# Last chunk's keys straight from SBUF, the first shift turned by TensorE, low parts formed from PSUM

**Trace summary.** The page is one execution under the profiler, slowest core; times in us unless marked ns, Lnnn a source line. Parts: engine busy times, 40 slices in busy tenths (PEclk is TensorE's granted clock), DMA queues, the critical chain, the costliest instruction groups (busy, mean ns, idle before and its releaser), DMA issues.

```text
span 2005.4 us, 31471 instructions
## 1 busy us (share of the span) xinstructions
PE 1750.5 (87%) x11520; PEld 997.9 (50%) x11520; DVE 1450.5 (72%) x2617; ACT 1083.1 (54%) x1998; POOL 1179.5 (59%) x974
## 2 busy tenths in 40 slices
PE   5698869999899886999979977799997988599997
PEld 3576434444377543444447744344435764344443
DVE  4686777777478577777648857777766876787774
ACT  0586333656578432566648823266665863336564
POOL 0685354666768346566768723666676853546666
PEclk8898978999999897999989989899998989889999
DMA  4000043001110025101020003500111000430011
GB/s 126 1 2 1 18 158 85 17 11 39 53 33 2 1 72 167 30 9 48 1 85 2 2 1 117 140 12 17 41 34 52 2 2 0 171 89 16 12 37 43
DMA packets 55714, 87.56 MB, mean 44 GB/s; under 512 B 13188, under 2 KB 32004, under 8 KB 52868
## 3 DMA queue, kind: packets, MB, share of 16 engines
q1 hardware_dynamic: 55560, 85.54, 14.5%
HBM read 49.68 MB, written 35.70 MB: 43 GB/s over the span
## 4 chain that ended last, share of the span: by engine, by line
PE 65%; DVE 14%; ACT 10%; issue 4%; POOL 3%; DMA 2%; SPq 2%; POOLq 0%; ACTq 0%; DVEq 0%
PE PS L1175 12%; PE PS L1300 11%; PE PS L1288 9%; PE PS L1313 5%; PE PS L1069 5%; DVE MXP L861 4%; PE PS L1096 3%; PE PS L1077 3%; PE PS L1218 3%; PE PS L1106 3%; ACT HT L525 2%; ACT HTR L528 2%; PE PS L1245 2%; DVE QKS L911 2%; ACT PHIQ L563 2%
## 5 line engine op out<-in xcount | busy, mean ns | idle before, releaser
L498 POOL TENSOR_TENSOR TS<-PR 128x1024 f32<-128x1024 f32 (+1 forms) x256 | 573.1, 2239 | 336.7 <-ACT PR L664 336.7
L861 DVE TENSOR_REDUCE MXP<-PS 128x1 f32<-128x512 f32 x960 | 598.0, 680 | 202.7 <-PE PS L1175 199.3
L664 ACT ACTIVATE PR<-PS 128x512 f32<-128x512 f32 x960 | 504.8, 602 | 425.9 <-PE PS L1288 422.4
L1175 PE MATMUL PS<-KOP,QOP 96*128 96x512 f32 x960 | 422.8, 460 | 45.1 <-DMA KOP<-k_scr 34.2
L1288 PE MATMUL PS<-QOP,KOP 97*128 97x512 f32 x960 | 379.4, 409 | 18.1 <-ACT PR L664 12.7
L1175 PEld LDWEIGHTS PS<-KOP,QOP 96*128 96x128 f32 x960 | 190.7, 200 | 300.3 <-DVE MXP L861 174.7
L1300 PE MATMUL PS<-PR,V 128*32 128x512 f32 x1920 | 273.1, 606 | 0.0
L1288 PEld LDWEIGHTS PS<-QOP,KOP 97*128 97x128 f32 x960 | 181.3, 192 | 85.6 <-ACT PR L664 50.2
L445 POOL TENSOR_TENSOR RSTD<-VE,minus_half 128x4 f32<-128x4 f32 x32 | 33.9, 1060 | 237.6 <-DVE VE L758 237.6
L1313 PE MATMUL PS<-TS,ones 128*32 128x512 f32 x960 | 133.2, 593 | 5.4 <-POOL TS L498 5.4
L1069 PE MATMUL PS<-W1T,HTR 128*128 128x512 f32 x384 | 115.1, 438 | 21.2 <-POOL HTR L402 21.0
(11 more groups left out here) (144 smaller groups left out, 2691.0 us busy)
## 6 DMA issues: line engine op xcount, KB each, us to landing
KOP<-k_scr SPq DMA_DIRECT2D x84, 256.0 KB, 6.0
k_scr<-QKS SPq DMA_DIRECT2D x64, 256.0 KB, 2.8
QOP<-q_scr SPq DMA_DIRECT2D x180, 64.0 KB, 2.0
q_scr<-QKS SPq DMA_DIRECT2D x40, 256.0 KB, 2.8
X<-in_L_attn_x_dram SPq DMA_DIRECT2D x16, 512.0 KB, 4.8
out_dram<-X SPq DMA_DIRECT2D x16, 512.0 KB, 3.1
QOP<-MXT SPq DMA_DIRECT2D x240, 0.5 KB
KOP<-k_scr SPq DMA_DIRECT2D x48, 64.0 KB, 2.0
```

The costliest lines, as they stand in the source:

```text
L498: g.tensor_tensor(sums(k)[:, 0:len(stage)], pair[:, :, 0], pair[:, :, 1], ALU.add).then_inc(S["psum_t"], 1)
L664: a.activation(PR[:, k % 2, w, q], bank(score_bank(p, n, w, q)), ACT.Exp).then_inc(S["ex"], 1)
L861: v.tensor_reduce(MXP[:, u % 2, i, kc:kc + 1], bank(max_bank(p)), AX.X, ALU.max).then_inc(S["am_rd"], 1)
L1175: mm(bank(max_bank(p)), QOP[0:96, u % QS6, i * P:(i + 1) * P], KOP[0:96, h % KS6, kc * CH:(kc + 1) * CH], start=True, stop=True).then_inc( ...
```

**Timings so far.**

| what | us |
|---|---|
| median of three runs | 2008.32 (2004.5 to 2009.01) |
| the profiled execution, its time | 2007.16 |
| the profiled execution, its span | 2005.4 |
| TensorE matmul busy | 1750.5 (87%) |
| VectorE busy | 1450.5 (72%) |
| GpSimd busy | 1179.5 (59%) |
| ScalarE busy | 1083.1 (54%) |
| low parts, subtraction on VectorE | once per block, 13 blocks a batch |

**Computes.**

```python
h = _layernorm(x) * (1 + ca) + sa
x = x + ga * attn_ref(h, ...)              # favor+ features, per head
h = _layernorm(x) * (1 + cb) + sb
x = x + gb * ffn_ref(h, ...)
# in ffn_ref, for each expert e (512 tokens):
xm = xn[..., :d // 2**e]
q, k, v = xm @ q_w[:, :m].T + q_b, xm @ k_w[:, :m].T + k_b, xm @ v_w[:, :m].T + v_b
...
attn = softmax(einsum('bhqd,bhkd->bhqk', q, k) * scale)
out_e = einsum(attn_out[:, chunk, :m], o_w[:m, :m]) + o_b[:m]
```

**Modification.** The keys of head 0 of the last chunk are copied from QKS into KOP directly, before their store; their reload is dropped. The row of ones is loaded in the first chunk's turn. The shift of unit 0 is transposed by four matmuls against the identity into row 96 of a PSUM bank and copied by ScalarE, in place of VectorE's transposition and four transfers. Low parts are formed from PSUM (add bias, subtract high part), so that ScalarE no longer writes TMP; the scale of the queries is folded into their weights. TensorE waits for the low part before it reuses a bank, and in iteration 3 the third block comes behind the transposes of RB. The base sums of expert 0 move into slots 1, 3 and 5 of GpSimd, and VectorE waits for the base sums only in slot 9.

```diff
@@ SyncE
+                        if s == NC - 1 and t == 0:
+                            for r, half in ((0, 0), (32, 0), (64, 1)):
+                                sp.dma_start(KOP[r:r + DH, 0, e * CH:(e + 1) * CH].bitcast(F32),
+                                             QKS[0:DH, n % 3, half].bitcast(F32)).then_inc(S[f"kf{e}"], 16)
...
+                    if s < NC - 1:
+                        for r, half in ((0, 0), (32, 0), (64, 1)):
+                            sp.dma_start(KOP[r:r + DH, 0, e * CH:(e + 1) * CH].bitcast(F32),
+                                         k_scr[half, 0:DH, e * CH:(e + 1) * CH]).then_inc(S[f"kf{e}"], 16)
...
-                load_shift(0)
@@ GpSimd
+                for e in results[:-1]:
+                    for step in range(3):
+                        output_base(e, step)
...
+                    if k in (1, 3, 5):
+                        output_base(results[-1], k // 2)
@@ ScalarE
-                            a.activation(TMP[:, n % 2], bank(2 + n % 2), ACT.Identity, **kw).then_inc(S["q_tmp"], 1)
-                            a.activation(QKS[:, n % 3, 0], bank(2 + n % 2), ACT.Identity, **kw).then_inc(S["q_hi"], 1)
+                            a.activation(QKS[:, n % 3, 0], bank(2 + n % 2), ACT.Identity, bias=qk_bias(t)
+                                         ).then_inc(S["q_hi"], 1)
...
+                act.wait_ge(S["top_ps"], b + 1)
+                a.activation(QOP[96:97, 0, :], PS[96:97, 7, :], ACT.Copy).then_inc(S["top_sb"], 1)
@@ VectorE
+                            if u == 0:
+                                v.tensor_reduce(MXN[:, 0, 0:TPC], MXP[:, 0], AX.X, ALU.max, negate=True
+                                                ).then_inc(S["top"], 1)
+                                continue
...
-                            v.tensor_tensor(QKS[:, n % 3, 1], TMP[:, n % 2], QKS[:, n % 3, 0].bitcast(F32),
-                                            ALU.subtract).then_inc(S["q_lo"], 1)
+                            v.scalar_tensor_tensor(QKS[:, n % 3, 1], bank(2 + n % 2), qk_bias(t),
+                                                   QKS[:, n % 3, 0].bitcast(F32), ALU.add, ALU.subtract
+                                                   ).then_inc(S["q_lo"], 1)
...
-                dve.wait_ge(S["base"], NC * (b + 1))
                 for k in range(SLOTS):
+                    if k == STEPS + 1:
+                        dve.wait_ge(S["base"], NC * (b + 1))
@@ TensorE
+                def second_qk(some, ks):
+                    for n, t in some:
+                        j, w = t % 2, (1 if t < 2 else 0)
+                        if n >= 2:
+                            pe.wait_ge(S["q_lo"], NQ * b + n - 1)
...
+                        second_qk(blocks(s)[:2], ks)
+                        if it >= NC:
+                            second_qk(blocks(s)[2:], ks)
...
                     if it >= 3:
+                        if it < NC:
+                            second_qk(blocks(s)[2:], ks)
...
-                maxima((NC - 1) * EARLY, LOOK)
+                maxima(INSIDE, MAXU + 3)
+                pe.wait_ge(S["top"], b + 1)
+                for i in range(TPC):
+                    last = mm(PS[96:97, 7, i * P:(i + 1) * P], MXN[:, 0, i:i + 1], ident[:], start=True, stop=True,
+                              tile_position=(0, 96))
+                last.then_inc(S["top_ps"], 1)
+                maxima(MAXU + 3, LOOK)
```

More of the change, by code:

```diff
@@ L83, in adaln_block @@
     SHN = [len(range(i, NU, QS6)) for i in range(QS6)]
+    SHD = [len(range(i or QS6, NU, QS6)) for i in range(QS6)]
     LOOK, EARLY = 24, 4
@@ L183, in adaln_block @@
         XNT = sb("XNT", [P, KD, CH])
-        TMP = sb("TMP", [P, 2, CH])
         QKS = sb("QKS", [P, 3, 2, CH], F32R)
+        XSQ = sb("XSQ", [P, 2, NH * NM])
         TS1 = sb("TS1", [P, 2, 2, CH])
@@ L199, in adaln_block @@
         MT = sb("MT", [P, 2, CH])
-        XSQ = sb("XSQ", [P, 2, NH * NM])
         PS = ctx.enter_context(nc.psum_tensor("PS", [P, 8, CH], F32))
@@ L217, in adaln_block @@
                    den den_sb num num_sb denT rec rb rT mt yps x1
-                   ve2 rstd2 ve3 rstd3 h2a h2m h2 x2 x2T xn_sb qp q_tmp q_hi q_lo scr0 scr1 scr2 vp v2_sb init_ok
+                   ve2 rstd2 ve3 rstd3 h2a h2m h2 x2 x2T xn_sb qp q_hi q_lo scr0 scr1 scr2 vp v2_sb init_ok
                    q_in0 q_in1 q_in2 q_in3 q_in4 q_in5 kf0 kf1 kf2 kf3 k_in1 k_in2 k_in3 k_in4 k_in5 k_in6 k_in7
-                   one_set one_st k_one am am_rd mxt shift0 shift1 shift2 shift3 shift4 shift5
+                   one_set one_st k_one am am_rd top top_ps top_sb mxt shift0 shift1 shift2 shift3 shift4 shift5
                    sc_b ex pv psum_t den2 cs_up c_out pool_own rcp at at_last base ops fin st0 st1 st2 st3 fin_n dve_own""".split()
@@ L258, in acc_rows, with qk_bias, shifted_at @@
             return DH * len(stages[p])
+        def qk_bias(t):
+            return QBS[:, t - 2:t - 1] if t >= 2 else COLS[:, 3, t:t + 1]
         def stored(b, n):
             return scr[n % 3], 32 * (QSN[n % 3] * b + n // 3 + 1)
+        def shifted_at(b, u):
+            i = u % QS6
+            return shift[i], 64 * (SHD[i] * b + len(range(i or QS6, u + 1, QS6)))
         def over_tiles(tile):
@@ L323, in batch @@
                     wait_all(sp, stored(b, n0), stored(b, n0 + 2))
-                    for r, half in ((0, 0), (32, 0), (64, 1)):
-                        sp.dma_start(KOP[r:r + DH, 0, e * CH:(e + 1) * CH].bitcast(F32),
-                                     k_scr[half, 0:DH, e * CH:(e + 1) * CH]).then_inc(S[f"kf{e}"], 16)
+                    if s < NC - 1:
+                        for r, half in ((0, 0), (32, 0), (64, 1)):
+                            sp.dma_start(KOP[r:r + DH, 0, e * CH:(e + 1) * CH].bitcast(F32),
+                                         k_scr[half, 0:DH, e * CH:(e + 1) * CH]).then_inc(S[f"kf{e}"], 16)
+                    if s == 0:
+                        sp.dma_start(KOP[96:97].bitcast(F32).rearrange("o s t -> o (s t)"),
+                                     one_scr.rearrange("(o s) t -> o (s t)", o=1)).then_inc(S["k_one"], 16)
                     for u in range(QS6):
@@ L336, in load_shift @@
                 def load_shift(u):
-                    sp.wait_ge(S["mxt"], NU * b + u + 1)
+                    sp.wait_ge(S["mxt"], (NU - 1) * b + u)
                     for g in range(4):
@@ L342, in batch @@
                 wait_all(sp, *[stored(b, n) for n in range(NQ - 3, NQ)])
-                sp.dma_start(KOP[96:97].bitcast(F32).rearrange("o s t -> o (s t)"),
-                             one_scr.rearrange("(o s) t -> o (s t)", o=1)).then_inc(S["k_one"], 16)
                 load_k(1)
-                load_shift(0)
                 for h in range(2, KS6):
@@ L483, in batch, with output_base @@
                 own_g(g.tensor_tensor(OWG[:], OWT[:], gate.broadcast_to([P, KD, D]), ALU.mult))
-                for e in results:
+                def output_base(e, step):
                     s, m = slot_of[e], width[e]
[L486 to L490, removed]
+                    if step == 0:
+                        own_g(g.tensor_tensor(Hh[:, slot(s), 0:m], Hh[:, slot(s), 0:m], OB[:, 0:m]
+                                              .rearrange("p (o d) -> p o d", o=1).broadcast_to([P, TPC, m]), ALU.add))
+                    elif step == 1:
+                        own_g(g.tensor_tensor(Hh[:, slot(s)], Hh[:, slot(s)], gate.broadcast_to([P, TPC, D]), ALU.mult))
+                    else:
+                        g.tensor_tensor(X[:, slot(s)], X[:, slot(s)], Hh[:, slot(s)], ALU.add).then_inc(S["base"], 1)
+                for e in results[:-1]:
+                    for step in range(3):
+                        output_base(e, step)
                 for k in range(SLOTS):
                     stage = stages[k // STEPS]
+                    if k == 0:
+                        pool.wait_ge(*stored(b, NQ - 2))
                     pool.wait_ge(S["ex"], exps(b, k // STEPS, k % STEPS, len(stage) - 1, 1))
@@ L499, in batch @@
                                     ).then_inc(S["psum_t"], 1)
+                    if k in (1, 3, 5):
+                        output_base(results[-1], k // 2)
+                        if k == 5:
+                            own_g.leave(B)
                     for i, (z, at) in enumerate(RECIPROCALS):
@@ L621, in batch @@
                         for n, t in blocks(it - 3):
-                            j = t % 2
                             act.wait_ge(S["qp"], NQ * b + n + 1)
-                            if n >= 2:
-                                act.wait_ge(S["q_lo"], NQ * b + n - 1)
                             if n >= 3:
                                 act.wait_ge(*stored(b, n - 3))
[L628 to L631, removed]
-                            a.activation(TMP[:, n % 2], bank(2 + n % 2), ACT.Identity, **kw).then_inc(S["q_tmp"], 1)
```

(30 more changed lines are left out.)

**Outcome.** Run time stayed within half a per cent, down by 0.37%.

The changed kernel takes 2000.97 us (median of 12 runs, 1997.94 to 2003.19), the kernel before 2008.41 us (12 runs, 2004.50 to 2010.69). The ratio is 0.9963 with a 95% interval of 0.9954 to 0.9972: faster by 5.6 to 9.2 us, where 22 us were forecast. The profiled execution has a span of 1997.5 us, with TensorE busy for 1756.1 us, VectorE 1445.9 us, ScalarE 1056.1 us (27 us less, TMP is gone) and GpSimd 1170.9 us.

What follows compares the result with a forecast made beforehand. A chain of hand-overs, not any engine's limit, was taken to bound each batch's passage from projections to attention slots. 8 - 2.5 = 5.5 us per batch, 22 us in four: 2008.3 - 22 = 1986 us, range 1972 to 1999 us.

Steps and rivals of the forecast that it cites:

- save 8 us per batch behind the last transposes: At each batch's passage from projections to attention slots, the first score was to come 8 us earlier than the old shift landed.
- The landing forecast near 292.5 us: Last chunk's keys, copied to the operand before their store, with SyncE issuing older query loads until about 289 us.
- the first score forecast near 300.3 us: After VectorE's earlier maxima near 293.5 us: nine reductions of 0.62 us, then about 1.2 us for the turn.
- the low part stalls the earlier stage by 2 to 3 us: The third block waits for the first low part, the output projection behind it; the next stage starts 2 to 3 us late.
- the term of 2.5 us for the stall: Loss per batch subtracted from the 8 us gain, for the third block's wait in the earlier stage.
- the way to the other side: Low-part stall of 9 us or more per batch, through a lowered clock, giving about 2013 us; chance of slower 0.04.
- an operation from PSUM is not held up by GpSimd: Low parts no longer read two SBUF operands while GpSimd works; about 0.7 us expected for each, plus waits.
- GpSimd's three moved instructions cost nothing: Three instructions of 2.4 us each lie in slots where GpSimd has room, so no cost was counted.

**Why the prediction was wrong in its sum.**

The main cause first: in the changed kernel TensorE may not reuse the bank of a query or key block until VectorE has formed its low part from that bank, and TensorE works through its list in order, so value matmuls and the output projection that need nothing of it stand behind that wait. TensorE idled 5.98, 2.00 and 6.16 us so in the first batch, in iterations 3, 4 and 5 of the loop over chunks (counted from 0). That cost some 8 to 8.5 us per batch and ate nearly all of the 9 us won later: 2 to 5 us are left of it in four batches, and the medians differ by 7.4 us. With that wait taken out and the low parts formed as before, the three iterations took 42.4 us per batch instead of 50.2 us (before the change 41.7 and 42.3 us in two traces). With nothing changed but the value matmuls and the projection put ahead of the waiting block, the kernel took 1987.79 us instead of 2000.97 us.

- The prediction said that quick low parts, keys from SBUF and the turn by TensorE save 8 us per batch behind the last transposes. This held: from those transposes to the first score the kernel went from 27.7 to 18.8 us in the mean of the batches. The details were off both ways, so part of the fit is luck: counted from the last transposes of the first batch the keys landed 10.1 us later, where 11.7 us were forecast, and from there to the first score it took 9.1 us, where 7.8 us were forecast. The low parts took 0.73 to 0.75 us each, and the turn took 1.79 us of TensorE, at a granted clock of 0.50, ahead of six maxima of 3.56 us, where 1.2 us with ScalarE's copy had been put. The landing forecast near 292.5 us came at 297.0 us and the first score forecast near 300.3 us at 306.1 us, because both were counted on from transposes at 280.8 us, which now began at 286.85 us.
- It said that the low part stalls the earlier stage by 2 to 3 us. This is the step that failed: the term of 2.5 us for the stall was too small by more than a factor of three, as the stall measured 8 to 8.5 us per batch. In iteration 3 the delay was 4.9 us. The wait itself ended about when expected (TensorE went on at 246.34 us), but from there the block and the eight value matmuls behind it held the projection up until 251.5 us: 5.1 us, where the same work had needed 2.7 us before the change, the values alone 3.44 us where they had taken 1.89 us.
- It looked at iteration 3 alone, and so put the rest at nothing. The same wait stood in iteration 5, where the low part comes late because VectorE, ahead of it in its own list, centres its input and for that waits for a reciprocal deviation from GpSimd: 6.16 us idle, 2.6 us on the stretch. Before the change this block's matmul was done ahead of the wait, and only ScalarE stood. Iteration 4 lost 0.2 to 0.9 us.
- It named a stall of 9 us or more, by a lowered clock, as the way to the other side, gave it a chance of 0.04, and gave the clock no share of the likely sum. With 8 to 8.5 us that case nearly came, and the kernel stayed faster because slightly more than the forecast 8 us was won. In the 5.1 us behind the first wait the granted clock was 0.51, over 9 us 0.76, a mixture of 1.2 and 2.4 GHz; in the same stretch of the kernel with the waiting block put last it was 1.00 until that block. The Trainium skill (TensorE: Matmul & The Clock Gate, section HAM oscillation — how this bites in real kernels) says that a wait for data, when it is long enough, makes the matmuls behind it start cold, at the lower clock; the traces agree, with 3.44 against 1.89 us for the same eight matmuls behind 5.98 us of idle time.
- It said that an operation from PSUM is not held up by GpSimd. This held: 52 low parts took 732 to 753 ns, where the old form with two SBUF inputs took 676 to 2861 ns. With the old form put back the kernel took 1988.83 us, also faster than the changed one, because its shorter stretches in iterations 3 and 5 (5.4 and 2.6 us less) were worth more than the 5.2 us that it lost at the end of each batch. The Trainium skill (SBUF — State Buffer, section SBUF: two separate sides) calls the ports that VectorE and GpSimd share an exclusive lock, held for the whole instruction, which a VectorE operation with two SBUF inputs can have to wait for; the two ranges agree with that.
- It said that GpSimd's three moved instructions cost nothing. The traces show no cost: from the first to the last score of a batch it took 223.7 to 223.8 us, before 223.9 to 225.8 us. They were never moved alone.

The parts build up thus, from 2008.4 us: low parts from PSUM alone, on the old kernel, 2026.5 us; with the keys direct and base sums moved as well (not separated), but the shift by transfers, 2018.8 us; with TensorE's turn as well, 2001.0 us; with the waiting block last, 1987.8 us.

**What to carry to other kernels.**

When a reader of a PSUM bank changes from a quick engine to a busy one, the bank comes free later: look for every place where an engine that works in order asks for that bank, and put what does not need it ahead of the wait. Count such a stall in each iteration that has it, with what follows it priced at the lower clock. And an early input pays only if the next hand-over is early too: SyncE's list, with 0.3 to 0.7 us for nearly every issue here, was as much a queue as any engine.

**What the runs showed of the hardware beyond that.**

Getting VectorE to an operation earlier can put it beside GpSimd. In iteration 3 of the changed kernel the products of the first attention were ready 3.3 us earlier in the first batch (0.8 us of it because the whole iteration began earlier), and the centring that follows (one SBUF tensor, two scalars per partition) met GpSimd's two instructions on Hh. Timeline rows of the first batch, before and then after:

```profile
240.90 4.79 POOL L471 TENSOR_TENSOR Hh<-Hh,MODB 128x1024 f32<-128x1024 f32 x2 [1.39 <-DVE Hh L761]
...
244.49 2.33 DVE L761 TENSOR_SCALAR X<-Hh,MV,RSTD 128x256 f32<-128x256 f32 x4
```

```profile
240.06 4.76 POOL L485 TENSOR_TENSOR Hh<-Hh,MODB 128x1024 f32<-128x1024 f32 x2 [1.39 <-DVE Hh L785]
...
241.16 4.46 DVE L785 TENSOR_SCALAR X<-Hh,MV,RSTD 128x256 f32<-128x256 f32 x4
```

One of the four took 2496 ns, where the four before had a median of 402 ns and a longest of 1355 ns. That the two engines stood in each other's way is read from their overlap; no run parted them. Of the 3.3 us only 1.2 us were left at the end of the centring.

And filling one wait can lower the clock elsewhere. The changed kernel worked through 9 us of its first batch without a stop, idled 1.54 us and had iteration 4 at a clock of 1.00. With the waiting block put last, that work had moved ahead; gaps of 2.85 and 1.54 us then lay before iteration 4 with 1.06 us of work between them, and its clock was 0.81.
